# Score matmuls of the 16 heads in one run on two halves of the TensorE rows, with retained rows and state sums in the middle of the step

**Trace summary.** How to read it: one execution, slowest core, us unless ns; L and a number is a source line. 1 busy time by engine, 2 the same in 40 slices (tenths; PEclk the granted TensorE clock), 3 DMA queues, 4 the chain that set the end, 5 groups by cost and what they waited for, 6 DMA issues and landing times.

```text
span 890.3 us, 15998 instructions; the slowest of 8 cores (886.7 to 890.3 us)
## 1 busy us (share of the span) xinstructions
PE 871.6 (98%) x5888; PEld 468.6 (53%) x5888; DVE 398.6 (45%) x747; ACT 319.4 (36%) x508; POOL 157.9 (18%) x157
## 2 busy tenths in 40 slices
PE   7899999999999999999999999999999999999997
PEld 3464565666666666666544444444444444444444
DVE  5753457777777777776610134001440014400144
ACT  4641154555544554444544201332114411133200
POOL 3551022333333333343320000000000000000000
PEclk9999999999999999999999999999999999999999
DMA  8989999654454444333589133101331013310132
GB/s 255 325 147 180 193 216 151 115 109 97 102 114 112 102 96 96 73 72 72 166 288 324 48 120 107 36 0 35 110 106 36 1 36 107 107 36 0 36 107 95
DMA packets 24988, 100.80 MB, mean 113 GB/s; under 512 B 2768, under 2 KB 3024, under 8 KB 20688
## 3 DMA queue, kind: packets, MB, share of 16 engines
q1 hardware_dynamic: 21600, 69.89, 24.6%
q0 software_dynamic: 3312, 29.89, 20.3%
HBM read 110.78 MB, written 31.46 MB: 160 GB/s over the span
## 4 chain that ended last, share of the span: by engine, by line
PE 88%; DMA 6%; POOL 2%; issue 1%; DVE 1%; SPq 1%; ACT 1%; DVEq 0%; POOLq 0%; ACTq 0%
PE ring L808 54%; PE psc L808 17%; PE pR L808 15%; DMA EB<-cxp 3%; DMA WW<-w1b 3%; PE ring L960 1%; POOL scA L317 1%; PE ring L883 1%; PE ring L1003 1%; SPq L249 0%; POOL rs L314 0%; POOL AB L375 0%; POOL biA L320 0%; SPq L252 0%; DVE EB L561 0%
## 5 line engine op out<-in xcount | busy, mean ns | idle before, releaser
L808 PE MATMUL ring<-xnT,WW 128*128 128x128 bf16 (+1 forms) x1792 | 229.0, 288 | 1.3 <-issue 0.8
L808 PEld LDWEIGHTS ring<-xnT,WW 128*128 128x128 bf16 x1792 | 133.6, 98 | 92.6 <-issue 1.9
L808 PE MATMUL ring<-WW,xnT 128*128 128x512 bf16 x768 | 176.4, 379 | 0.9 <-DVE AB L496 0.9
L619 DVE TENSOR_TENSOR EB<-psc,EB 128x512 f32<-128x512 f32 (+1 forms) x17 | 11.5, 676 | 278.6 <-PE psc L808 278.6
L706 ACT ACTIVATE CHB<-ring,CHB 128x512 bf16<-128x512 f32 x128 | 87.9, 687 | 128.5 <-PE ring L808 128.4
L808 PEld LDWEIGHTS ring<-WW,xnT 128*128 128x128 bf16 x768 | 73.0, 98 | 80.1 <-issue 1.5
L802 ACT ACTIVATE EB<-EB 128x512 f32<-128x512 f32 (+1 forms) x33 | 20.4, 619 | 203.6 <-DVE EB L619 203.6
L653 ACT ACTIVATE AB<-ring,CHB 128x128 bf16<-128x128 f32 x128 | 36.6, 368 | 79.8 <-PE ring L808 79.1
L808 PE MATMUL ring<-WW,EB 128*128 128x512 bf16 x272 | 61.5, 379 | 0.0
L808 PE MATMUL psc<-WW,CHB 128*128 128x512 bf16 (+1 forms) x272 | 59.8, 373 | 0.0
L808 PE MATMUL psc<-AB,CHB 128*128 128x512 bf16 (+1 forms) x272 | 59.8, 373 | 0.0
(11 more groups left out here) (148 smaller groups left out, 987.6 us busy)
## 6 DMA issues: line engine op xcount, KB each, us to landing
CHB<-xseg SPq DMA_DIRECT2D x16, 512.0 KB, 4.6
w2b<-w POOLq DMA_DIRECT2D x8, 1024.0 KB, 10.2
EB<-xseg SPq DMA_DIRECT2D x32, 256.0 KB, 3.6
EB<-s_scr SPq DMA_DIRECT2D x32, 256.0 KB, 3.9
out<-EB SPq DMA_DIRECT2D x31, 256.0 KB, 2.2
w1b<-w POOLq DMA_DIRECT2D x6, 1024.0 KB, 10.8
WW<-w1b SPq DMA_DIRECT2D x1, 6144.0 KB, 24.5
xnT<-cxp SPq DMA_DIRECT2D x4, 1024.0 KB, 32.3
```

The source lines that it names most:

```text
L619: v.tensor_tensor(z, bank[4 + u % 4][:, 0:w], b2S[:, c0:c0 + w], ALU.add).then_inc(d_z, 1)
L808: return t.matmul(o, l, r, start=start, stop=stop, skip_group_check=True)
```

**Starting point.**

| what | before |
|---|---|
| time, median of 3 runs | 892.09 us (891.23 to 1062.98) |
| profiled execution, its own time | 891.83 us |
| profiled execution, span of the slowest core | 890.3 us (886.7 to 890.3 over the cores) |
| TensorE busy | 871.6 us, 98% of the span, 5888 matmuls |
| VectorE busy | 398.6 us, 45% |
| ScalarE busy | 319.4 us, 36% |
| GpSimd busy | 157.9 us, 18% |
| chain of waits, shares of the span | TensorE 88%, DMA 6%, GpSimd 2% |

**Reference program.**

```python
xn = layernorm(x)
Q, K, V = xn @ Wq + bq, xn @ Wk + bk, xn @ Wv + bv          # 16 heads of 64
mask[i, j] = 0.99 ** (i - j) if i >= j else 0
retained = ((Q @ K.T) / 8 * mask) @ V                        # per head
normed = (retained - mean) * rsqrt(var + eps) * gamma + beta
s = (normed * sigmoid(xn @ Wg + bg)) @ Wo + bo
g = silu(gelu(xn @ w1 + b1) @ w2 + b2)
out = x + s * g
```

**Patch.** The transposed K is stored unpadded, and the two heads of a pair are contracted each over its own 64 rows, the upper and the lower half, in alternation. All 16 score matmuls are issued in one run; the heads of the upper rows and those of the lower rows go to different halves of psc (pairs 0 to 3) and of pR (pairs 4 to 7). VectorE masks them into four buffers. The retained rows go to psc in one run after V(i, 0), and the state sum into pR right behind. The statistics of the retained rows and the state update move ahead on VectorE; on ScalarE one copy of K replaces two; two zeroings on GpSimd fall away.

```diff
-    Kpad = AB[:, 4096:6144]
+    KTb = AB[:, 4096:5120]
-    Pb = [AB[:, 8192:8704], AB[:, 8704:9216]]
+    Pb = [AB[:, 8192:8704], AB[:, 8704:9216], AB[:, 5120:5632], AB[:, 5632:6144]]
...
-        e.memset(Kp4[0:64, :, 1, :], 0.0).then_inc(g_ms, 1)
-        e.wait_ge(g_ms, 2)
-        e.memset(Kp4[64:128, :, 0, :], 0.0).then_inc(g_ms, 1)
-        e.wait_ge(g_ms, 3)
...
         def mask(a, b):
             v.wait_ge(p_sc, 4 * a + b + 1)
-            if 4 * a + b >= 2:
-                v.wait_ge(p_pv, 4 * a + b - 1)
-            v.tensor_tensor(Pb[b % 2]..., psc[:, 512 * (b % 2):512 * (b % 2) + 512]...
+            if a >= 1:
+                v.wait_ge(p_pv, 4 * (a - 1) + b + 1)
+            v.tensor_tensor(Pb[b]..., [psc, pR][b // 2][:, 512 * (b % 2):512 * (b % 2) + 512]...
...
         # VectorE, step i
-            mask(a, 0); G(a, 0); mask(a, 1); G(a, 1); V(i, 0); mask(a, 2); V(i, 1); mask(a, 3)
-            r_stats(a, 0); x_stats(i + 2); r_stats(a, 1); r_scale(8); x_scale(i + 2)
-            state(a); late(a)
+            mask(a, 0..3); G(a, 0); G(a, 1); V(i, 0); r_stats(a, 0); r_stats(a, 1)
+            V(i, 1); state(a); x_stats(i + 2); r_scale(8); x_scale(i + 2); late(a)
...
         def KT(c):
-            a.copy(Kp4[0:64, :, 0, :], src[0:64]).then_inc(a_kt, 1)
-            a.copy(Kp4[64:128, :, 1, :], src[64:128]).then_inc(a_kt, 1)
+            a.copy(KTb, ringb[slot(c, U_KT if c else U_AT)]).then_inc(a_kt, 1)
...
-        def scores(a, b):
-            if b == 0:
-                t.wait_ge(a_q, 2 * a + 2)
-                t.wait_ge(a_kt, 2 * a + 2)
-                t.wait_ge(d_su, 2 * a + 2)
-            elif b >= 2:
-                t.wait_ge(d_m, 4 * a + b - 1)
-            for h in range(4 * b, 4 * b + 4):
-                c0 = 512 * (b % 2) + 128 * (h % 4)
-                i = mm(psc[:, c0:c0 + 128], Kpad[:, 128 * h:128 * h + 128],
-                       Qb[a % 2][:, 128 * (h // 2):128 * (h // 2) + 128], True, True)
-            i.then_inc(p_sc, 1)
+        def scores(a):
+            t.wait_ge(a_q, 2 * a + 2)
+            t.wait_ge(a_kt, a + 1)
+            t.wait_ge(d_su, 2 * a + 2)
+            if a >= 1:
+                t.wait_ge(d_t, a)
+            for hp in range(NP):
+                for hh in range(2):
+                    r0, k = 64 * hh, hp % 4
+                    i = mm([psc, pR][hp // 4][:, 512 * hh + 128 * k:512 * hh + 128 * k + 128],
+                           KTb[r0:r0 + 64, 128 * hp:128 * hp + 128],
+                           Qb[a % 2][r0:r0 + 64, 128 * hp:128 * hp + 128], True, True)
+                    if k == 3:
+                        i.then_inc(p_sc, 1)
...
+        def retained(a):
+            t.wait_ge(a_sb, 2 * a + 2)
+            t.wait_ge(d_v, 2 * a + 2)
+            for b in range(4):
+                t.wait_ge(d_m, 4 * a + b + 1)
+                if b % 2 == 0:
+                    for hp in range(2 * b, 2 * b + 4):
+                        mm(psc[:, 128 * hp:128 * hp + 128], Qb[a % 2][...], Sbd[...], hp % 4 == 0, False)
+                for k in range(4):
+                    h = 8 * (b // 2) + 2 * k + b % 2
+                    i = mm(psc[:, 64 * h:64 * h + 64], Pb[b][:, 128 * k:128 * k + 128],
+                           Vb[a % 2][:, 64 * h:64 * h + 64], False, True)
+                i.then_inc(p_pv, 1)
...
         # TensorE, step i
-            K(i); scores(a, 0); G(a, 0); scores(a, 1); G(a, 1); V(i, 0)
-            retained(a, 0); scores(a, 2); V(i, 1); retained(a, 1); scores(a, 3)
-            Q(i, 0); retained(a, 2); asT(o); Q(i, 1); retained(a, 3)
-            xT(i + 1); KT(i); su(a); O(o, 0); O(o, 1)
+            K(i); scores(a); G(a, 0); G(a, 1); V(i, 0); retained(a); su(a); V(i, 1)
+            Q(i, 0); asT(o); Q(i, 1); xT(i + 1); KT(i); O(o, 0); O(o, 1)
```

More of the change, by code:

```diff
@@ L134, in build_nc @@
     Kt = [AB[:, 2048:3072], AB[:, 3072:4096]]
-    Kpad = AB[:, 4096:6144]
-    Kp4 = Kpad.rearrange("p (h two n) -> p h two n", two=2, n=128)
+    KTb = AB[:, 4096:5120]
     Vb = [AB[:, 6144:7168], AB[:, 7168:8192]]
-    Pb = [AB[:, 8192:8704], AB[:, 8704:9216]]
+    Pb = [AB[:, 8192:8704], AB[:, 8704:9216], AB[:, 5120:5632], AB[:, 5632:6144]]
     xnb = AB[:, 9216:10240]
@@ L234, in build_nc @@
     a_xn, a_xt, a_at = SEM("xn_ready"), SEM("xnT_ready"), SEM("asT_ready")
-    a_q, a_kt, a_sb, a_sig, a_o = (SEM("q_ready"), SEM("kpad_ready"), SEM("sbd_ready"),
+    a_q, a_kt, a_sb, a_sig, a_o = (SEM("q_ready"), SEM("kt_ready"), SEM("sbd_ready"),
                                    SEM("sigmoid_ready"), SEM("o_evicted"))
@@ L347, in pool_prog @@
         e.wait_ge(l_bg, 16)
-        e.wait_ge(g_ms, 3)
+        e.wait_ge(g_ms, 1)
         for i in range(1, NC + 2):
@@ L485, in dve_prog @@
                 cS[r0:r0 + 64, C_BK:C_BK + NP].unsqueeze(2).broadcast_to([64, NP, 64]), ALU.mult))
+        pR3 = pR[:, :].rearrange("p (h n) -> p h n", n=128)
         psc3 = psc[:, :].rearrange("p (h n) -> p h n", n=128)
@@ L518, in mask @@
             v.wait_ge(p_sc, 4 * a + b + 1)
-            if 4 * a + b >= 2:
-                v.wait_ge(p_pv, 4 * a + b - 1)
-            v.tensor_tensor(Pb[b % 2].rearrange("p (h n) -> p h n", n=128),
-                            psc[:, 512 * (b % 2):512 * (b % 2) + 512].rearrange(
+            if a >= 1:
+                v.wait_ge(p_pv, 4 * (a - 1) + b + 1)
+            v.tensor_tensor(Pb[b].rearrange("p (h n) -> p h n", n=128),
+                            [psc, pR][b // 2][:, 512 * (b % 2):512 * (b % 2) + 512].rearrange(
                                 "p (h n) -> p h n", n=128),
@@ L527, in r_stats @@
             v.wait_ge(p_pv, 4 * a + 2 * ns + 2)
-            step(v.bn_stats(bnst[:, 108 + 6 * ns:114 + 6 * ns], pR[:, 512 * ns:512 * ns + 512]))
+            step(v.bn_stats(bnst[:, 108 + 6 * ns:114 + 6 * ns], psc[:, 512 * ns:512 * ns + 512]))
         def x_stats(c):
@@ L555, in state @@
                 v.scalar_tensor_tensor(S3[r0:r0 + 64], S3[r0:r0 + 64], D128,
-                                       psc3[r0:r0 + 64, :, r0:r0 + 64], ALU.mult, ALU.add
+                                       pR3[r0:r0 + 64, :, r0:r0 + 64], ALU.mult, ALU.add
                                        ).then_inc(d_su, 1)
@@ L560, in late @@
             v.wait_ge(g_gg, a + 1)
-            v.scalar_tensor_tensor(tS, pR[:, :], mv[:, 18:19], GG, ALU.subtract, ALU.mult
+            v.scalar_tensor_tensor(tS, psc[:, :], mv[:, 18:19], GG, ALU.subtract, ALU.mult
                                    ).then_inc(d_t, 1)
@@ L585, in dve_prog @@
                 K(i)
-            mask(a, 0)
+            for b in range(4):
+                mask(a, b)
             G(a, 0)
-            mask(a, 1)
             G(a, 1)
@@ L591, in dve_prog @@
                 V(i, 0)
-            mask(a, 2)
+            r_stats(a, 0)
+            r_stats(a, 1)
             if i < NC:
                 V(i, 1)
-            mask(a, 3)
-            r_stats(a, 0)
+                state(a)
             if i + 2 < NC:
                 x_stats(i + 2)
[L599 to L602, removed]
                 r_scale(8)
@@ L606, in dve_prog @@
                 r_scale(9)
-            if 0 < a < NC - 1:
-                state(a)
             late(a)
@@ L660, in KT @@
             a.wait_ge(p_kt, c + 1)
-            if c == 0:
-                a.wait_ge(g_ms, 3)
-            else:
+            if c >= 1:
                 a.wait_ge(p_sc, 4 * c)
-            src = ringb[slot(c, U_KT if c else U_AT)].rearrange("p (h n) -> p h n", n=128)
-            a.copy(Kp4[0:64, :, 0, :], src[0:64]).then_inc(a_kt, 1)
-            a.copy(Kp4[64:128, :, 1, :], src[64:128]).then_inc(a_kt, 1)
+            a.copy(KTb, ringb[slot(c, U_KT if c else U_AT)]).then_inc(a_kt, 1)
         def sbd(c):
@@ L763, in act_prog @@
                 asT(o, slot(i, U_AT))
-            else:
+            Q(i, 1)
+            if i + 1 < NC:
                 xT(i + 1)
[L766 to L769, removed]
+            KT(i)
             if o >= 0:
-                KT(i)
                 O(o, 0, slot(i, U_O0))
@@ L917, in K @@
                 elif ns == 1:
-                    t.wait_ge(a_kt, 2 * c)
+                    t.wait_ge(a_kt, c)
                 for dm in range(NDM):
@@ new lines, in retained @@
+        def retained(a):
+            t.wait_ge(a_sb, 2 * a + 2)
+            t.wait_ge(d_v, 2 * a + 2)
+            for b in range(4):
+                t.wait_ge(d_m, 4 * a + b + 1)
+                if b % 2 == 0:
+                    for hp in range(2 * b, 2 * b + 4):
+                        mm(psc[:, 128 * hp:128 * hp + 128], Qb[a % 2][:, 128 * hp:128 * hp + 128],
+                           Sbd[:, 128 * hp:128 * hp + 128], hp % 4 == 0, False)
+                for k in range(4):
[3 more added lines that the diff above has]
+                i.then_inc(p_pv, 1)
@@ L994, in su @@
             for hp in range(NP):
-                i = mm(psc[:, 128 * hp:128 * hp + 128], Kt[a % 2][:, 128 * hp:128 * hp + 128],
```

(17 more changed lines are left out.)

**Predicted.** The prediction took TensorE to bound each step: 7.0 us saved by halving the scores, less about 1 to 2 us for entering and leaving the half-row form, the move about nothing; likeliest 886 us, range 883 to 891 us.

**Effect.** New time over old: 0.9956, so close to no change.

| what | before | after |
|---|---|---|
| time, median | 892.09 us (5 of 6 runs, 891.07 to 892.83) | 887.81 us (6 runs, 887.07 to 889.36) |
| ratio after to before | | 0.9956, 95% interval 0.9943 to 0.997 |
| profiled execution, its own time | 891.83 us | 887.07 us |
| span of the slowest core | 890.3 us | 885.5 us (881.9 to 885.5 over the cores) |
| TensorE busy | 871.6 us | 867.1 us, 5888 matmuls |

The kernel is 0.4% faster, 4.3 us by the medians. Medians, here and in the experiments, leave out the slow runs (1062.98 us for the sixth of the kernel before), which in the experiments show a lower granted clock on one die. In the tables of 40 slices the granted clock of TensorE stands at 9 in every slice on both sides, and its mean over a core is 0.996 to 1.000 before and 0.997 to 1.000 after, so the clock explains nothing here.

What follows compares the result with a forecast made beforehand.

Steps and rivals of the forecast that it cites:

- What bounds the kernel: Each step of the walk: TensorE matmuls follow without a gap for 20.98 us, so only TensorE time taken out shortens it.
- Halving the scores, 7.0 us: Scores of each step: heads of a pair side by side, 0.88 us to 0.44 us, over 16 steps 7.0 us.
- Entering and leaving, 1 to 2 us: Ends of the half-row scores, once a step: about 1 to 2 us off the gain, priced by no trace row.
- The move: Retained rows and VectorE's `late` earlier in the step: neither costs nor brings much; the scores' new wait for psc is met.
- The last chunk: End of the walk: the lost 0.9 us wait for the state update probably goes into the 0.4 us w1 wait.
- The other side: Scores: half-row matmuls without overlap, some 0.22 us each, 3.5 us a step, kernel about 934 us; over 2% slower: chance 0.04.

**Why the prediction was right, and which of its terms was too small.**

The main cause of the gain is the overlap of the two row halves in the scores: 0.88 us of TensorE time a step became 0.65 us, and TensorE, which has no gap in a step, shortens by just that, 20.98 to 20.75 us. With the new order kept and K padded again the step was 20.98 us and the kernel took 891.78 us, 0.999 of before. The gain is thus 0.23 us for each of the 16 runs of scores, 3.7 us of the 4.3 us; the rest is within the spread of the runs and of the few waits at the ends of the walk.

- **What bounds the kernel.** The prediction took TensorE as the only bound of a step and counted only TensorE time. Right: ScalarE lost 18 us of busy time (319.4 to 301.0 us), but with K padded in the new order, where the 16 scores cost TensorE the old 0.88 us, the step was the old one to 0.01 us.
- **Halving the scores, 7.0 us.** The prediction let 0.88 us become 0.44 us if the heads of a pair run side by side. The streams do: pairs start 3 to 4 ns apart and follow each other at 0.056 us, 0.45 us for eight. With the upper matmuls alone issued twice the step grew by 0.44 us, with both by 0.45 us: an extra matmul on the lower half costs nothing beside one on the upper half, as two separate streams have it. The Trainium skill, on the page TensorEngine Tiling (Array Packing), section Tiling Modes, says that tiles operate independently, and the trace agrees.
- **Entering and leaving, 1 to 2 us.** This is the term that was too small. It was an allowance that no row of the trace before could price. Each end costs 0.10 us, 0.20 us a step, 3.2 us over 16 runs of scores: nearly half of what the overlap brings. With the scores split in two runs of eight, a second entry and exit added 0.20 us a step and the kernel stood at 0.9988 of before. What the ends show in the trace is that no weight load runs ahead across them: padded, the first weights of the scores were loaded 0.21 us ahead of the first score, in half-row form only with it, after 0.42 us without a load, and the same holds for the projection behind the scores. By the records load and matmul start together behind the gap, so the gap lies ahead of both; what fills it no run shows. The likeliest time of 886 us, which took the allowance at its low end, was too low by 1.8 us for this reason; with 3.2 us in place of 1 to 2 us the same sum gives 888 us. The section Tiling Modes of the Trainium skill's page TensorEngine Tiling (Array Packing) also says that a change of the tiling mode drains TensorE; the gap of 0.10 us ahead of the scores, which the padded form doesn't have, agrees with it, and the section gives no price.
- **The move costs nothing.** The prediction held the new wait of the scores for VectorE's `late` to be met and VectorE to have slack for four masks during G. Right: in the steady steps TensorE waits for neither.
- **The last chunk.** The prediction said that the lost wait for the state update goes into the wait for the load of w1. Right on the core that was followed: 4.66 us ahead at the scores of the last chunk, 3.89 us ahead at the first matmul that needs the load, with a wait of 1.07 us where there was none on that core. The new order alone does it: with K padded in it, the wait for the state is gone too, and five of eight cores wait 1.4 to 2.0 us for the load, against four that wait 0.2 to 0.6 us before.
- **The other side.** Half-row matmuls that don't overlap, each at 0.22 us, would have made some 934 us. Nothing of the kind: they stream at 0.056 us a pair.
- Not foreseen and small: in the first step the transpose of xn moved behind the second half of Q, and the next K waits 1.4 us for its eviction, where two waits of 0.9 and 0.7 us fell away.

**What to carry to other kernels.**

Here matmuls that contract over 64 rows ran at twice the pace when they were spread over both halves of the array, but each run of them paid 0.20 us at its ends, while a pair saved 0.055 us: two runs of four pairs only broke even (20.95 us a step against 20.98 us), and eight pairs in one run kept half of the gain. So gather all such matmuls into one run, and count the ends before counting the overlap. When the whole step is bound by one engine, ask also what stands after it: here a load that is issued at the end of the walk took back 0.8 us on the core that was followed.

**What the runs showed of the hardware that was not expected.**

- The halves needn't be issued in turn. With four upper matmuls ahead of four lower ones the lower ones started 13 to 14 ns behind the upper ones, before upper ones that precede them in the program, and the step was 20.76 us against 20.75 us. The Trainium skill, on the page TensorE: Matmul & The Clock Gate, section Part 3: Packing small matmuls, says that matmuls start and end strictly in program order; in this run their starts did not across the two halves, and the measurement decides. With the upper matmuls alone issued twice it was the same: a matmul into pR started at 306.44, before the last one into psc at 306.48, although all into psc stand ahead of it in the program.
- Entering and leaving the half-row form cost 0.10 us each, whether or not a wait stood ahead of the run, and whether the run had 8, 16 or 32 matmuls.
- No weight load ran ahead across the change of form: the first load came with the first matmul at both ends, where loads within one form ran ahead by up to 0.21 us.
